# Store order, step order and waits changed in a cross-attention and expert-layer kernel

**Profiler page.** One profiled execution on the slowest core, in us unless ns is written; L12 is line 12 of the kernel. 1 busy time (PEld: TensorE's weight loads), 2 busy tenths in 40 slices (PEclk: granted clock), 3 DMA queues, 4 the chain that ended last, 5 costly groups with the idle time before them and its releaser, 6 DMA issues.

```text
span 1071.6 us, 14530 instructions
## 1 busy us (share of the span) xinstructions
PE 1050.9 (98%) x5388; PEld 891.6 (83%) x5388; DVE 747.2 (70%) x1336; ACT 389.5 (36%) x651; POOL 615.1 (57%) x546
## 2 busy tenths in 40 slices
PE   8999999999999999999999999999999999999998
PEld 7889988988887778888877788888888888888886
DVE  7774665676567887797789898765666665666655
ACT  5333324334333444334425342333333333332331
POOL 0212102122334966777778888768677777668661
PEclk9999999999999999999999999999999999999999
DMA  9112225255776341114234443493311211221202
GB/s 334 69 41 99 60 50 148 61 140 136 237 246 191 122 39 59 62 57 54 87 113 41 129 126 104 140 320 115 113 61 60 74 42 60 74 74 47 74 28 79
DMA packets 114134, 111.65 MB, mean 104 GB/s; under 512 B 20880, under 2 KB 96400, under 8 KB 114064
## 3 DMA queue, kind: packets, MB, share of 16 engines
q1 hardware_dynamic: 113696, 110.58, 35.6%
q10 hardware_dynamic: 368, 0.15, 0.1%
HBM read 79.05 MB, written 31.65 MB: 103 GB/s over the span
## 4 chain that ended last, share of the span: by engine, by line
PE 84%; DVE 10%; issue 2%; POOL 2%; DMA 1%; ACT 1%; SPq 0%; DVEq 0%; ACTq 0%
PE bank L83 45%; PE bank L1660 32%; PE bank L1666 4%; PE bank L1491 2%; PE bank L1674 1%; DVE a_stack L1332 1%; DMA x2l<-ot_lo 1%; POOL wgu_lo L659 1%; DVE tmp L1341 1%; DVE a_stack L1330 1%; DVE a_tmp L1324 1%; DVE tmp L1454 1%; DVE xres L1348 1%; DVE tmp L1367 1%; DVE tmp L1449 0%
## 5 line engine op out<-in xcount | busy, mean ns | idle before, releaser
L1660 PE MATMUL bank<-x2t,wgu_hi 128*128 128x512 f32 x1144 | 353.0, 390 | 0.0
L659 POOL TENSOR_TENSOR wgu_lo<-wgu_raw,wgu_hi 128x512 fp32r<-128x512 f32 (+2 forms) x144 | 215.6, 1508 | 88.3 <-ACT wgu_hi L810 86.8
L1660 PEld LDWEIGHTS bank<-x2t,wgu_hi 128*128 128x128 f32 x1144 | 214.9, 188 | 44.2
L1660 PE MATMUL bank<-x2t,wgu_lo 128*128 128x512 f32 x572 | 224.6, 393 | 3.1 <-DVE a_tmp L1321 2.1
L810 ACT CAST wgu_hi<-wgu_raw 128x512 fp32r<-128x512 f32 (+1 forms) x129 | 93.7, 727 | 224.2 <-PE bank L1666 187.2
L1348 DVE TENSOR_TENSOR xres<-xres,bank 128x512 f32<-128x512 f32 x176 | 120.2, 683 | 50.6 <-PE bank L83 49.9
L83 PE MATMUL bank<-wd_hi,at_second 128*128 128x512 f32 x336 | 130.8, 389 | 0.0
L1660 PEld LDWEIGHTS bank<-x2t,wgu_lo 128*128 128x128 f32 x572 | 107.4, 188 | 27.2 <-DVE a_tmp L1321 3.4
L631 POOL TENSOR_TENSOR kt_lo<-ctxt_raw,kt_hi 128x256 fp32r<-128x256 f32 x32 | 23.5, 764 | 140.3 <-ACT kt_hi L835 140.3
L1341 DVE TENSOR_TENSOR tmp<-tmp,scalars 128x512 f32<-128x512 f32 x88 | 99.3, 1129 | 3.8 <-DMA scalars<-scals 0.8
L83 PE MATMUL bank<-wd_hi,at_first 128*128 128x512 f32 x256 | 99.9, 390 | 0.4 <-issue 0.4
(11 more groups left out here) (216 smaller groups left out, 2258.7 us busy)
## 6 DMA issues: line engine op xcount, KB each, us to landing
wgu_raw<-in_w_gate_up SPq DMA_DIRECT2D x43, 512.0 KB, 4.1
wd_raw<-in_w_down SPq DMA_DIRECT2D x22, 512.0 KB, 4.9
a_stacks<-a_stack SPq DMA_DIRECT2D x22, 192.0 KB, 1.9
a_stack<-a_stacks SPq DMA_DIRECT2D x22, 192.0 KB, 4.0
ctxt_raw<-in_ctx_t SPq DMA_DIRECT2D x8, 512.0 KB, 11.2
ctx_raw<-in_ctx SPq DMA_DIRECT2D x8, 512.0 KB, 8.4
x<-x_raw SPq DMA_DIRECT2D x8, 512.0 KB, 11.3
sums_raw<-x SPq DMA_DIRECT2D x16, 256.0 KB, 3.8
```

The costliest lines, as they stand in the source:

```text
L659: last = nc.gpsimd.tensor_tensor(wgu_lo[:, part], raw_of(quad)[:, part], f32(wgu_hi[:, part]), ALU.subtract)
L1660: last = nc.tensor.matmul(out_bank[:], stationary, moving, start=begins and n == 0, stop=n == len(pairs) - 1, skip_group_check=True)
```

**Timings so far.**

| what | value |
|---|---|
| time, median of 3 | 1072.21 us |
| the profiled execution: time, span | 1073.4 us, 1071.6 us |
| busy: TensorE, VectorE, GpSimd, ScalarE | 1050.9 (98%), 747.2 (70%), 615.1 (57%), 389.5 us (36%) |
| chain that ended last, by engine | PE 84%, DVE 10%, issue 2%, POOL 2%, DMA 1%, ACT 1% |
| store of x2l of batch 5: issue to landing | 281.85 us, 11.16 us later |
| DMA in 270 to 300 us | 74% busy, 210 GB/s |

**Reference program.**

```python
def layer(x, ctx, g_xattn, g_ffn, wq, wk, wv, wo, gate_w, mask_up_w, gate_proj_w, up_proj_w, down_proj_w, inv_map):
    # x, ctx: 8 x 256 x 512; 64 experts in 8 groups of 8; inner width 352
    h = layernorm(x)
    q, k, v = h @ wq.T, concat(ctx, h @ wk.T), concat(ctx, h @ wv.T)
    x = x + tanh(g_xattn) * (softmax(q @ k.T / sqrt(512)) @ v) @ wo.T
    h = layernorm(x).reshape(2048, 512)
    scores = softmax(h @ gate_w.T)
    flat = top8_kept_else_zero(scores)[:, inv_map]          # tokens x groups x 8
    scalar = flat.sum(-1)
    soft = softmax(where(flat == 0, -1e9, flat))
    hg = h[:, None] + einsum('ngi,ghi->ngh', soft, mask_up_w)
    a = silu(einsum('ngh,gih->ngi', hg, gate_proj_w)) * einsum('ngh,gih->ngi', hg, up_proj_w)
    d = einsum('ngi,ghi->ngh', a, down_proj_w)
    return x + tanh(g_ffn) * einsum('ng,ngh->nh', scalar, d)
```

**Modification.** In batch 7 the x2 store is issued ahead of the first block loads; at quad 2 the x2 store goes ahead of the weight load. In VectorE's list quad 2's second_sum and a_tile go ahead of quad 1's second_activations; route_groups(B - 3) moves from quad 2 to quad 4 and route_scalars(B - 3) from quad 3 to quad 5, with ScalarE's exponential and SyncE's store moved along. The last weight group of quad 1 is subtracted in one GpSimd operation instead of two. The reciprocal square root takes a seed and two cubic steps (10 instructions, 11 with the one that adds epsilon) instead of a seed, a copy and three Newton steps (13 with it). Projections wait for xnt_lo by halves, the first transposes go by token tile, and norm_hi(1) goes ahead of the first Exp.

```diff
-NEWTON = 3
-NORM_STEPS = 5 + 3 * NEWTON
+REFINE = 2
+CUBIC = 0.375 ** 0.5
+NORM_STEPS = 4 + 4 * REFINE
...
                 if b == B - 1:
                     sp.wait_ge(s_piece_out, 32 * PIECES)
                     load_weights(quads[0])
+                if b >= 2:
+                    store_x2(b - 2, ot_hi, ot_lo)
+                if b == B - 1:
                     sp.wait_ge(s_q, 2 * B)
                     load_block(0, 0)
                     load_block(0, 1)
-                if b >= 2:
-                    store_x2(b - 2, ot_hi, ot_lo)
...
+                if q == 2:
+                    store_x2(B - 1, x2r_hi, x2r_lo)
                 if 1 <= q < QUADS - 2:
                     sp.wait_ge(s_fw_lo, 3 * q + 3)
                     load_weights(quads[q + 2])
...
-                if q == 2:
-                    store_x2(B - 1, x2r_hi, x2r_lo)
-                if q == 3:
+                if q == 5:
                     store_scalars(B - 3)
...
-                parts = [slice(w, w + 1) for w in range(group.start, group.stop)] if quad.q in (1, 2, 3) else [group]
+                parts = [slice(w, w + 1) for w in range(group.start, group.stop)] if quad.q in (2, 3) or quad.q == 1 and n < 2 else [group]
...
+                if part.first:
+                    norm_hi(1)
                 for t in range(ST):
                     eng.wait_ge(s_bias, 2 * b + t + 1)
...
-                    if part.first and t == 0:
-                        norm_hi(1)
...
                 if q == 3:
-                    exponentials(tokens=B - 2, groups=B - 3)
+                    exponentials(tokens=B - 2)
                 if q == 5:
                     weights_copy(B - 2, at=7)
-                    exponentials(tokens=B - 1)
+                    exponentials(tokens=B - 1, groups=B - 3)
...
-                step(nc.vector.tensor_scalar(bits, bits, -1.0, RSQRT_SEED, ALU.mult, ALU.add))
-                step(nc.vector.tensor_copy(y, bits.bitcast(F32)))
-                for _ in range(NEWTON):
+                step(nc.vector.tensor_scalar(y.bitcast(I32), bits, -1.0, RSQRT_SEED, ALU.mult, ALU.add))
+                for _ in range(REFINE):
                     step(nc.vector.tensor_tensor(z, y, y, ALU.mult))
-                    step(nc.vector.scalar_tensor_tensor(out=z, in0=z, scalar=-0.5, in1=v, op0=ALU.mult, op1=ALU.mult))
-                    step(nc.vector.scalar_tensor_tensor(out=y, in0=z, scalar=1.5, in1=y, op0=ALU.add, op1=ALU.mult))
+                    step(nc.vector.scalar_tensor_tensor(out=z, in0=z, scalar=CUBIC, in1=v, op0=ALU.mult, op1=ALU.mult))
+                    step(nc.vector.scalar_tensor_tensor(out=w, in0=z, scalar=1.25 / CUBIC, in1=z, op0=ALU.subtract, op1=ALU.mult))
+                    step(nc.vector.scalar_tensor_tensor(out=y, in0=w, scalar=1.875, in1=y, op0=ALU.add, op1=ALU.mult))
...
-                if q != 1:
+                if q not in (1, 2):
                     second_sum(quad)
...
                 if q == 3:
+                    route_top(B - 2)
+                if q == 4:
+                    dve.wait_ge(s_scal_out, 16 * (B - 3))
+                    route_groups(B - 3)
+                if q == 5:
                     route_scalars(B - 3)
-                    route_top(B - 2)
-                if q == 5:
                     route_shares(B - 3)
...
+                if q == 1:
+                    second_sum(quads[2])
+                    a_tile(quads[2])
                 if q >= 1:
                     second_activations(quad)
-                if q == 2:
-                    dve.wait_ge(s_scal_out, 16 * (B - 3))
-                    route_groups(B - 3)
...
+                    for n, (stationary, moving) in enumerate(pairs):
+                        if lands is not None and e == 2 * j and n % 6 == 0:
+                            pe.wait_ge(s_xnt_lo, 2 * lands + 1 + n // 6)
...
+            def first_transposes():
+
+                for t in range(ST):
+                    pe.wait_ge(s_xn, t + 1)
+                    for h in range(DT):
+                        last = nc.tensor.transpose(bank[2 + h // 2][:, (h % 2) * S + t * P:(h % 2) * S + (t + 1) * P],
+                                                   xn[:, t, h * P:(h + 1) * P], ident[:])
+                        if t == ST - 1 and h % 2:
+                            last.then_inc(s_xnt, 1)
...
-                pe.wait_ge(s_xnt_lo, 2 * b + 2)
...
-                    project_t(0, 0, s_q, j)
+                    project_t(0, 0, s_q, j, lands=b if j == 0 else None)
...
-                    pe.wait_ge(s_xnt_lo, 4)
-                    project_t(1, 2, s_k, 0)
+                    project_t(1, 2, s_k, 0, lands=1)
...
-            norm_transposes(0)
+            first_transposes()
```

More of the change, by code:

```diff
@@ L1040, in rsqrt_of_variance @@
                 v, z, bits = var_eps[:, 0:width], newton[:, 0:width], seed[:, 0:width]
+                w = bits.bitcast(F32)
                 step(nc.vector.tensor_scalar(v, variance, EPS, None, ALU.add))
                 step(nc.vector.tensor_scalar(bits, v.bitcast(I32), 1, None, ALU.logical_shift_right))
-                step(nc.vector.tensor_scalar(bits, bits, -1.0, RSQRT_SEED, ALU.mult, ALU.add))
-                step(nc.vector.tensor_copy(y, bits.bitcast(F32)))
-                for _ in range(NEWTON):
+                step(nc.vector.tensor_scalar(y.bitcast(I32), bits, -1.0, RSQRT_SEED, ALU.mult, ALU.add))
+                for _ in range(REFINE):
                     step(nc.vector.tensor_tensor(z, y, y, ALU.mult))
-                    step(nc.vector.scalar_tensor_tensor(out=z, in0=z, scalar=-0.5, in1=v, op0=ALU.mult, op1=ALU.mult))
-                    step(nc.vector.scalar_tensor_tensor(out=y, in0=z, scalar=1.5, in1=y, op0=ALU.add, op1=ALU.mult))
+                    step(nc.vector.scalar_tensor_tensor(out=z, in0=z, scalar=CUBIC, in1=v, op0=ALU.mult, op1=ALU.mult))
+                    step(nc.vector.scalar_tensor_tensor(out=w, in0=z, scalar=1.25 / CUBIC, in1=z, op0=ALU.subtract, op1=ALU.mult))
+                    step(nc.vector.scalar_tensor_tensor(out=y, in0=w, scalar=1.875, in1=y, op0=ALU.add, op1=ALU.mult))
             def norm_stats(t0, t1):
@@ L1476, in mm, with project_t @@
                 return accumulate(nc, out_ap, pairs)
-            def project_t(m, b0, ready, j):
+            def project_t(m, b0, ready, j, lands=None):
                 for e in (2 * j, 2 * j + 1):
-                    last = mm(bank[b0 + e // 2][:, (e % 2) * S:(e % 2 + 1) * S],
-                              split_products(lambda k: w_hi(m)[:, k, e * P:(e + 1) * P], lambda k: w_lo(m)[:, k, e * P:(e + 1) * P],
-                                             lambda k: xnt_hi[:, k, :], lambda k: xnt_lo[:, k, :], range(DT)))
+                    pairs = split_products(lambda k: w_hi(m)[:, k, e * P:(e + 1) * P], lambda k: w_lo(m)[:, k, e * P:(e + 1) * P],
+                                           lambda k: xnt_hi[:, k, :], lambda k: xnt_lo[:, k, :], range(DT))
+                    for n, (stationary, moving) in enumerate(pairs):
+                        if lands is not None and e == 2 * j and n % 6 == 0:
+                            pe.wait_ge(s_xnt_lo, 2 * lands + 1 + n // 6)
+                        last = nc.tensor.matmul(bank[b0 + e // 2][:, (e % 2) * S:(e % 2 + 1) * S], stationary, moving,
+                                                start=n == 0, stop=n == len(pairs) - 1)
                     if e % 2:
                         last.then_inc(ready, 1)
+            def first_transposes():
[6 more added lines that the diff above has]
+                            last.then_inc(s_xnt, 1)
             def transposes(src, b0, ready):
```

**Predicted.** TensorE, busy 98% of the span, was taken as the bound, so only its idle and half-clock stretches could yield gain. The terms 1.75 + 4.1 + 0 = 5.9 us gave 1066.3 us, range 1063.5 to 1069.2.

**Effect.** The kernel needs nearly the same time, 0.32% less.

| kernel | median of 12, us | ratio to the kernel before (95% interval) |
|---|---|---|
| before, beside it | 1071.62 | |
| changed | 1068.98 (1066.97 to 1071.29) | 0.9968 (0.9953 to 0.9982) |

The change is faster by 0.32% by the ratio, 3.4 us, and by 2.6 us by the medians. The profiled execution of the changed kernel took 1067.69 us (span 1065.9 us), 1.3 us under its median; that of before took 1073.4 us, 1.8 us over. So the two profiled executions differ by 5.7 us where the kernels differ by about 3, and part of what their traces show is chance.

A forecast was written before the change was run, and what follows sets the result against it.

The forecast's parts named there:

- the start: Ahead of the first and key projections: waits for xnt_lo shrink by 0.85 and 0.9 us, half clock probably stays; together 1.75 us.
- the store: Batch 7: x2 store ahead of block loads removes the 2.3 us soft_out wait and 1.8 us of half clock; together 4.1 us.
- Quads 1 to 3: Waits for wgu_lo (0.9 us) and a_tmp (1.2 us) go, but GpSimd reaches wd_lo late for down products; counted zero.
- The ways to the slow side: GpSimd's quad 2 delay reaches quads 3 and 4 (route_groups 3.2 us), block loads late at quad 0: 1075 us; slower 0.04.

**Why the prediction had the direction and the mechanisms, and twice the gain.**

The forecast was 5.9 us less, 1066.3 us in a range from 1063.5 to 1069.2; measured were 1068.98 us against 1071.62 us, 2.6 us less (3.4 us by the ratio). That lies 0.2 us inside the range, and it is a gain of under 0.5%, where the forecast held one of over 0.5% the likelier (0.57 to 0.39). That the range held is partly luck: the start gave more than forecast and covered part of what the store and the quads fell short.

The main cause of the outcome: the new start (cubic steps, transposes by tile, waits by halves, norm_hi ahead) and the x2 store of batch 5 ahead of the block loads together give 3.9 us, as the change without its quad part showed (1068.13 against 1072.03 us), and the new order of VectorE's list at quad 2 (the next sparse tile ahead of quad 1's second activations) takes back 1.9 us of it, as the change with that order alone put back showed (1067.42 against 1069.3 us). What the other quad changes do (the single operation, the moved store and routing) would be 0.6 to 0.7 us of gain by medians of kernels that did not run beside each other, which is not settled.

- The store, forecast as 4.1 us: 2.3 us of wait for soft_out and 1.8 us of half clock behind it. This is the step that failed, in its size. Alone the store gave 1.7 us (1070.35 against 1072.03 us, by its interval not told from none), on top of the start 1.3 us (1069.42 to 1068.13 us). The mechanism held: in all six profiles with the store ahead of the block loads x2l landed 5.2 to 6.3 us after its issue, and batch 7 has no wait for soft_out; in the two with the store behind them it landed after 10.2 and 11.2 us. But both terms were taken from one execution that was itself 1.8 us over the median. With the store left where it was and only the start changed, the wait was 1.4 us and the clock stayed at 1.00. And of 35 executions of the kernel before, 8 had a mean granted clock of 1.000: the 1.8 us of half clock is paid in some executions, not in all, and the sum counted it whole. How long the wait is in most executions of the kernel before is not shown. Nor is the order of transfers all that delays x2l: in one profile it took 10.9 us in batch 6, with no block load ahead of it, and TensorE waited 1.7 us.
- The start, forecast as 1.75 us (0.85 us off the wait for xnt_lo ahead of the first projection, 0.9 us off the one ahead of the key projection) with the half clock there to stay: 2.6 us measured with that part alone (1069.42 against 1072.03 us). The wait ahead of the key projection went in all six profiles with the new start; up to 0.6 us for kt_lo came ahead of the scores. The other did not shrink: 1.6 us in both profiles with the old start, 1.4 to 2.7 us in the six with the new, and the first projection began at 10.7 to 12.0 us in place of 11.9 and 11.6. The waits in the first 50 us, the one for the identity aside, went from 4.4 us to 2.0 us in the pair of traces, but it was 3.5 us in the other profile with the old start and 2.2 to 2.7 us in the other five with the new. So the waits alone do not account for 2.6 us, and where the rest lies is open. The clock behind the first wait varies from execution to execution: from 12 to 15 us it was 0.50 and 1.00 in the two profiles with the old start, and 1.00 and 0.55 in two profiles of the same changed kernel. In that last pair the waits ahead of it differed too, 1.4 us against 0.5 and 2.1 us.
- Quads 1 to 3, forecast as zero: two waits gone (1.2 us for a_tmp, 0.9 us for wgu_lo) against a GpSimd that is late for the down products. The delay came as described, and the sign of the sum was missed: the wait for wd_lo (the low part of the down weights) is 2.83 us, and three more terms were not in it. VectorE's own third sum comes late too, 1.5 us, because the second activations now stand between the sparse tile and it; the 2.83 us wait is followed by half clock (0.97 over 60 us, 1.8 us); and the 0.9 us wait for wgu_lo went from quad 1 but came at quad 2, also with VectorE's order put back (1.4 us), and not with all quad changes put back, so that by these profiles one of the other quad changes brings it. The waits of 2.83 and 1.50 us came again in a second profile.
- The ways to the slow side, block loads late for quad 0 and 3.2 us of route_groups at quad 4, cost next to nothing: between 260 and 340 us the changed kernel has no TensorE wait, between 380 and 420 us 0.2 us.
- Going around wd_lo alone pays little. With the down weights ahead of the activations (at_second) in the lists of ScalarE and GpSimd the 2.8 us wait was gone, but GpSimd's wd_lo (3.27 us) then ran beside VectorE's second activations, which took 1.67 and 1.63 us in place of 0.69 each; TensorE waited 3.4 us for VectorE instead, and the kernel took 1068.0 us, not clearly less than the changed kernel.

**What to carry to other kernels.**

A wait or a stretch of half clock seen in one profile is one draw: before it goes into a sum, set the profiled execution's time beside the median, and count only what every execution pays. Where an engine's list is reordered to feed one consumer sooner, follow the work that was pushed back through every in-order list behind it (here VectorE, ScalarE, GpSimd, TensorE): the wait shows up at the next consumer, and on TensorE a wait can cost more than its length: here the 2.83 us one was followed by another 1.8 us lost to half clock.

**What the runs showed of the hardware that was not expected.**

- Granted clock after a wait. After TensorE waits of 2.29, 2.83 (two profiles) and 3.42 us within busy stretches the following products ran for some 3 to 4 us at the lower level, 1.2 GHz, 0.63 us for what takes 0.39; after waits of 1.4, 1.42, 1.50 and 1.69 us they did not. What one of the longer waits costs is thus, by estimate from these rows, about 1.7 us more than its length.
- VectorE beside GpSimd. A 128x512 VectorE operation on two SBUF operands took 0.69 us with GpSimd idle and 1.63 to 1.67 us with a GpSimd subtraction of 128x512 under way. The Trainium skill, page "SBUF — State Buffer", section "Who interferes with whom", says that a VectorE instruction with two SBUF inputs contends with a GpSimd instruction that reads SBUF; the pair of traces agrees.
